# Second attention: the weighing of values placed behind the first head of a group

## The edit

On TensorE, the weighing of the group two slots back is issued behind the turning of head 0, where it was issued behind the turning of head 1. The instructions, their operands and their waits are the same; the orders of the other engines are the same.

```diff
@@ -1929,7 +1929,7 @@
                             dots(s + 1, n - B_GROUPS, j + 1)
                         if has(s) and 1 <= n <= B_GROUPS:
                             turn_head(s, n - 1, j)
-                        if has(s) and j == 1 and 2 <= n <= B_GROUPS + 1:
+                        if has(s) and j == 0 and 2 <= n <= B_GROUPS + 1:
                             weigh(s, n - 2)
                         if (n, j) in jobs:
                             do_side(s, jobs[n, j])
```

## The computation

```python
x = x + attention_a(layernorm(x))
x = x + ffn(layernorm(x))
x = x + attention_b(layernorm(x))      # the change acts here
x = x + ffn(layernorm(x))

# inside attention_b, per head
fid = dots / max(|qq| |kq|, eps)
aw = 0.5 * fid * (1 + 0.1 * sin(pi * fid)) + 0.5 * (Q K^T) / sqrt(32)
probs = softmax(aw)
heads = probs V
attn = heads Wo + bo
```

## Baseline

| what | value |
|---|---|
| median of three runs | 3708.27 us (3707.61 to 3710.18) |
| profiled execution, its own time | 3719.43 us |
| profiled execution, its span | 3717.6 us |
| busy: TensorE, weight loads | 3133.9 us (84%), 2423.5 us (65%) |
| busy: VectorE, ScalarE, GpSimd | 2761.4 us (74%), 2198.9 us (59%), 1114.0 us (30%) |
| mean granted TensorE clock | 0.922 |
| weighing (L1915) runs from / to | 1868.7 us / 3110.0 us |
| seven stretches of 155 us within it, mean busy of each | TensorE 135.07, VectorE 127.80, ScalarE 121.35, GpSimd 61.24 us |

### Its profile

How to read it: one execution, slowest core, us unless ns; L and a number is a source line. 1 busy time by engine, 2 the same in 40 slices (tenths; PEclk the granted TensorE clock), 3 DMA queues, 4 the chain that set the end, 5 groups by cost and what they waited for, 6 DMA issues and landing times. The chain is left out here.

```text
span 3717.6 us, 70594 instructions
## 1 busy us (share of the span) xinstructions
PE 3133.9 (84%) x24024; PEld 2423.5 (65%) x24024; DVE 2761.4 (74%) x7223; ACT 2198.9 (59%) x5352; POOL 1114.0 (30%) x658
## 2 busy tenths in 40 slices
PE   6899898998991899997488888888888885599998
PEld 4666666666660888886256655556565554588887
DVE  4676666766766899993378888888878885599996
ACT  4676676766770444441377777777877775244443
POOL 1000000000000555551224333344433333355554
PEclk9999999999995999997699999989999997799999
DMA  5244343442421000001243434444343432211100
GB/s 88 43 67 60 50 68 52 67 60 43 64 35 63 9 16 18 18 18 67 39 64 52 69 63 71 61 72 66 59 73 58 71 58 38 74 35 35 35 29 23
DMA packets 134182, 190.46 MB, mean 51 GB/s; under 512 B 15126, under 2 KB 81558, under 8 KB 133142
## 3 DMA queue, kind: packets, MB, share of 16 engines
q1 hardware_dynamic: 133830, 185.95, 29.6%
HBM read 45.65 MB, written 28.84 MB: 20 GB/s over the span
## 5 line engine op out<-in xcount | busy, mean ns | idle before, releaser
L408 ACT ACTIVATE a_probs<-a_probs,a_negmax 128x176 f32<-128x176 f32 (+4 forms) x1024 | 501.6, 490 | 329.3 <-DVE a_negmax L331 328.9
L331 DVE CUSTOM_DVE_ANT_0 a_probs<-a_mask,a_score 128x176 f32<-128x176 f32 (+4 forms) x1024 | 403.3, 400 | 219.4 <-PE a_score L482 97.0
L493 PE MATMUL a_turned<-ident,a_probs 128*128 128x128 f32 (+1 forms) x2176 | 425.5, 287 | 79.8 <-DVE a_pT L340 71.9
L1646 DVE CUSTOM_DVE_ANT_0 b_u<-b_u,b_score 128x512 f32<-128x512 f32 x512 | 340.7, 681 | 136.0 <-PE b_score L1891 133.3
L1765 ACT ACTIVATE b_u<-b_u,b_negmax 128x512 f32<-128x512 f32 x512 | 367.1, 717 | 112.8 <-DVE b_negmax L1646 111.3
L1091 PE MATMUL f_y_bank<-f_wdT,f_hqT 128*128 128x256 f32 x1536 | 362.0, 386 | 52.4 <-DVE xs L964 50.3
L1638 DVE SCALAR_TENSOR_TENSOR b_u<-b_u,b_score 128x1024 f32<-128x1024 f32 x256 | 309.8, 1215 | 94.2 <-ACT b_u L1758 92.1
L1758 ACT ACTIVATE b_u<-b_score 128x1024 f32<-128x1024 f32 x256 | 262.3, 1025 | 163.4 <-PE b_score L1881 163.1
L1091 PEld LDWEIGHTS f_y_bank<-f_wdT,f_hqT 128*128 128x128 f32 x1536 | 286.6, 191 | 102.6 <-DVE xs L964 65.1
L1900 PE MATMUL b_turned<-ident,b_u 128*128 128x128 f32 x2048 | 320.0, 281 | 25.0 <-DVE b_pT L1652 20.5
L859 POOL TENSOR_TENSOR f_hq<-f_h_mark,f_nscale 128x704 f32<-128x704 f32 x128 | 203.3, 1588 | 424.2 <-DVE f_h_mark L958 424.2
(11 more groups left out here) (233 smaller groups left out, 7120.7 us busy)
## 6 DMA issues: line engine op xcount, KB each, us to landing
b_stack<-b_part SPq DMA_DIRECT2D x192, 256.0 KB, 8.3
a_stack_q<-a_part SPq DMA_DIRECT2D x192, 128.0 KB, 4.3
a_stack_k<-a_part SPq DMA_DIRECT2D x192, 128.0 KB, 5.8
xs<-in_x_dram SPq DMA_DIRECT2D x16, 512.0 KB, 8.4
x_before_b<-xs SPq DMA_DIRECT2D x16, 512.0 KB, 2.9
b_xin<-x_before_b SPq DMA_DIRECT2D x16, 512.0 KB, 12.3
b_xres<-x_before_b SPq DMA_DIRECT2D x16, 512.0 KB, 3.9
x_after_b<-b_xres SPq DMA_DIRECT2D x16, 512.0 KB, 5.8
```

The costliest lines, as they stand in the source:

```text
L331: dve.tensor_tensor_reduce(out=probs[:, n % 2, j, 0:keys(n)], in0=mask_of(n), in1=score[j][:, 0:keys(n)], scale=-1.0, scalar=3.0e38, op0=A ...
L408: act.activation(probs[:, n % 2, j, 0:keys(n)], probs[:, n % 2, j, 0:keys(n)], ACT.Exp, bias=negmax[:, n, j:j + 1], scale=-1.0, accum_out= ...
L493: m = nc.tensor.transpose(turned[j % 2][0:rows, u, :], chunk(n, probs[:, n % 2, j, :], u), ident[:])
L1646: dve.tensor_tensor_reduce(out=u[:, n, j, :], in0=u[:, n, j, :], in1=score[:, j, :], scale=-0.05, scalar=3.0e38, op0=ALU.add, op1=ALU.min, ...
```

## A guess before measuring

No engine alone bounds the second attention; TensorE, VectorE and ScalarE hand heads on in a loop. 0.4 + 0.5 + 0.7 - 1.5 = +0.1 us a sequence, about +2 us for 16, gives 3710 us, range 3693 to 3728.

## Measured

Change in run time: +1.5%.

The changed kernel takes 3760.88 us (median of four runs, 3755.32 to 3773.72) against 3707.94 us before: ratio 1.0149, 95% interval 1.0121 to 1.0176. It is 53 us slower, 1.4%. The profiled execution took 3755.32 us, with a span of 3753.5 us.

A forecast was written before the change was run, and what follows sets the result against it.

The forecast's parts named there:

- slot 5 gains 1.5 us: Slot 5, second attention: the weighing fits into TensorE's idle time, so VectorE's waiting pass starts some 1.5 us earlier.
- TensorE's idle time of 0.89 us: Slot 5: TensorE sits idle 0.89 us until VectorE has spread the norms; the weighing was to fit in there.
- VectorE's pass that waited 1.53 us for its score: Slot 5: the pass waited for its score to 2531.46 us and could start some 1.5 us earlier.
- Slots 3 and 4 lose about 0.4 us together: Ordinary slots: head 1's score waits behind the weighing, scores from head 2 on come 0.1 to 0.2 us later.
- The 0.7 us of slot 6: Slot 6: the wait for out_acc ends no earlier, and a score and a turning come behind it: 0.7 us lost.
- the 0.5 us of slot 7: Slot 7, where VectorE has small steps behind head 1: a loss of about 0.5 us.
- The prediction's way to the slower side: The loop's 0.3 us shows in each of slots 2 to 8: near 3725 us; slower by over 0.2% had chance 0.32.

## Review

### Why the prediction was wrong

The prediction said 3710 us, no change that can be told; measured were 3760.9 us, 1.0149 times the kernel before. The main cause is the order in slots 6 and 7: with these two slots alone put back behind head 1, the changed kernel took 3730.6 us, 30 of the 53 us less, and with slot 6 alone moved in the kernel before it took 3729.1 us instead of 3712.9 us. In slot 6 the weighing waits for VectorE to move out_acc away. That wait grew from 1.30 us to 2.02 us and more, because the score and the turning of head 1, done ahead of it before, now come behind it, and TensorE's granted clock falls to its lower level behind the longer wait in some sequences, which it never did in that slot before.

- **That slot 5 gains 1.5 us is the step that failed most.** It was the only gain of the sum: the weighing was to fit into TensorE's idle time of 0.89 us before the norms are spread, and VectorE's pass that waited 1.53 us for its score was to start that much earlier, in every sequence. The mean of slot 5 rose from 5.10 to 5.88 us instead, 2.3 us a sequence away from the forecast, 36 us in all. The wait of 1.53 us came from a sequence in which the clock had fallen in slot 5: its weighing took 1.94 us, not 1.08 us. In the sequences without a fall there (7 of 13), slot 5 took 4.37 to 4.47 us before, and VectorE waited 0.17 us at most.
- **The idle time that the weighing was to fill is no fixed part of slot 5 either.** The 0.89 us stood there only where VectorE's copy of the norms had been held up by GpSimd's add (1.4 to 1.6 us). In the changed kernel that copy is still late in three of the 13 sequences, the weighing does go into the idle time, and slot 5 takes 4.31 us, a gain of 0.07 us, since VectorE's own queue is as long as before. In the others the copy takes 0.4 us and the idle time is gone: the score of head 1 waits behind the weighing, VectorE waits 0.82 us for it, and slot 5 takes 5.22 us with the clock up and 7.0 to 7.2 us with it low. With the add on GpSimd issued late, which frees the copy in both kernels, slot 5 took 4.48 us with the order of before and 5.22 us with the new one.
- **The clock wasn't in the sum at all.** A fall in slot 6 costs 1.6 us and more: with slot 6 alone moved in the kernel before, that slot took 7.83 us in the sequences where the clock stayed up and 9.42 us in those where it fell. With the add issued late, the changed kernel had such falls in slot 6 in 12 of 15 sequences, and slot 6 took 9.98 us in the mean. The falls are not more in number: in slots 2 to 7 of 13 sequences there were nine before, at 1.5 to 1.6 us each, and ten after, nine of them at 1.5 to 2.0 us in their slot and one at 4.6 us over slots 6 and 7.
- **The collision in slot 4 wasn't in it either.** "Slots 3 and 4 lose about 0.4 us together" was right for the order: in sequences with neither a fall nor a late copy of the reciprocals they took 5.22 and 5.9 us against 5.03 and 5.77 us. But this delay brought VectorE's copy of the reciprocals, which had mostly been through ahead of GpSimd's add of 2.36 us, to start with it, and it took 2.4 to 2.6 us instead of 0.43 us in nine of 16 sequences. In six of these TensorE's clock fell behind it; in the one looked at, TensorE had sat idle for 2.99 us. Slot 4 went from 5.75 to 6.69 us in the mean.
- **The collision is no separate sum to be added.** With the add moved away the kernel before gained 29 us (3681.3 us) and the changed kernel gained nothing (3767.5 us): the clock no longer fell in slot 4, and it fell in slot 6 instead. With the add moved away and slots 6 and 7 put back as well, it took 3709.7 us, 58 us less.
- **The 0.7 us of slot 6 were right for the order** (7.16 to 7.83 us at full clock), and **the 0.5 us of slot 7 were undersized**: it went from 6.69 to 7.51 us, 0.8 us, at full clock, as VectorE's small steps of the middle and its pass over head 2 all start behind the later score of head 1. In the means the two slots lost 1.33 and 0.86 us.
- **The prediction's way to the slower side**, a loss of 0.3 us in each of the slots 2 to 8 and 3725 us, named the wrong places: with the clock up and no late copy of the reciprocals, slot 2 lost nothing, slots 3 and 4 lost 0.19 and 0.13 us, and slots 6 and 7 lost 0.67 and 0.82 us.

Where the clock didn't fall and the copy of the reciprocals wasn't late, slots 2 to 7 went from 33.4 to 35.15 us: 1.7 us, 28 us for 16 sequences. The other half is the clock and the collision, with a slot 5 that has no idle time where the copy of the norms is quick. Without any collision in either kernel, with the add issued late in both, the order alone costs 2.75 us a sequence at full clock (32.3 to 35.05 us in slots 2 to 7), 44 us of the 86 us between them. What stays open: what decides in which sequences the clock falls, and with it why the changed kernel with slots 3 and 4 put back ran anywhere from 3731.5 us, at a mean granted clock of 0.926, to 3773.1 us, at 0.918. No run shows either what the new order costs in slots 3 to 5 with all other slots left as before and the add in its old place.

### What to carry to other kernels

Put a product that waits for another engine behind the work that hides its wait: issuing it earlier doesn't make the wait end earlier, and pushes behind it what other engines are waiting for. Before a gain is read from one row, look up the granted clock of its stretch and the same slot in a few other sequences, since a wait that stands in one of two sequences is worth half, or nothing at all. Ask of an idle time, too, what makes it: the one that the weighing was to fill came from a collision, and was gone in the sequences in which the copy behind it came through at once. In a kernel whose engines hand over in a loop, half a microsecond of delay can move an instruction onto another engine's, so ask of each shift which copies on VectorE and which instructions on GpSimd it brings together.

### What the runs showed of the hardware

In these traces a VectorE copy between two SBUF tiles and the add on GpSimd exclude each other, and whichever starts first runs through. In the sequence of the changed kernel in which both start at 2370.42 us, the copy waits: it takes 2.64 us instead of 0.43 us and ends 0.29 us behind the add, and wherever in the eight traces it is the copy that waits, it ends 0.28 or 0.29 us behind the add. In another sequence of the changed kernel, both start at 2456.21 us and it is the add that is longer, 2.66 us instead of 2.35 us, and the copy has its 0.43 us (timeline):

```profile
2456.21 0.43 DVE L1659 COPY b_rec<-b_inv_sums 128x512 f32<-128x512 f32 x1
2456.21 2.66 POOL L1494 TENSOR_TENSOR b_x<-b_x,b_rows 128x1024 f32<-128x1024 f32 x1
...
2457.76 1.40 DVE L1630 COPY b_rn<-b_rn 128x512 f32<-128x512 f32 x1
```

The second copy, 1.5 us later, meets the running add and takes 1.40 us. So two starts that the trace shows within a hundredth of a microsecond can end in two ways: VectorE loses 2.2 us, or GpSimd loses 0.3 us and VectorE 1.0 us at its next copy.

The Trainium skill, in the page "SBUF — State Buffer", section "Who interferes with whom", says that a VectorE instruction in a 2-port mode and one of GpSimd contend for a shared pair of ports, held by the first for its whole instruction. For these copies against the add the traces agree (2.64 us for the copy, 2.66 us for the add). For GpSimd's power (L1472, 10.53 us) they don't: in the kernel before, the copy of the reciprocals ran inside it in nine sequences, mostly starting 0.54 us ahead of its end, in its 0.43 us, and there the measurement decides.

TensorE's granted clock fell behind idle times of 2.0 us in slot 6 in some sequences and not in others (4 of 15 in the changed kernel, 7 of 15 with slot 6 alone moved, 9 of 15 with slots 3 and 4 put back, 12 of 15 with the add late), and never behind idle times of 1.3 us in that slot (none of 60 sequences of four kernels). The runs don't tell what else decides it: in the kernel before, it also fell in slot 2 or slot 5 of some sequences, where no weighing waits for out_acc.
